# Bonus term of a WKV scan: four 32-column products, put on the diagonal of the score matrix, with a reordered step

## The edit

- **Bonus.** `usel` grows from 2 to 32 columns per channel group. Four products, one per group, use `usel` as weights in four 32-column tiles and let all 256 tokens of PY move, so the sums come out with heads on partitions, in X0. ACT copies them to SBUF (`turned_bonus`, in a5). Between k chunk 2 and level 2 two products with 8 picked columns of the identity turn them back, tokens on partitions, into 16 columns of L (`dg`). After the accept of level 4 DVE copies them through a diagonal mask onto the diagonal of `within` (`place_bonus`), so the values products include the bonus. POOL's product with V, ACT's copy L485 and DVE's y_front go. ACT squares y from PSUM and copies y to SBUF; PY is no longer the square's buffer.
- **Waits.** Level 0 no longer waits for the bonus copy; the bonus waits for the g gate, as it writes X0; k chunk 2 waits for the copy out of X0. wd2 goes to L and no longer waits for y.
- **Coefficients.** The a1 product moves ahead of level 5 and into X0, its tanh into a5 and ahead of the second copies; ACT makes both copies of group 0 first; lower_g moves behind mix 1.
- **Order.** PE: r 0, mix 0, r 1, mix 1, values 0, wd1, values 1, mix 2. ACT: wide copy 6, R and aw earlier; the g tanh ahead of abs_sum 2 and of the normalised x (in step 2 ahead of the split of W_o too). DVE: rk ahead of mix 2; norm shift behind the g gate, except in step 2.
- **Level 1.** The masked copy runs over the same elements with the longer axis innermost.

The changed lines, cut: unchanged lines, declarations, one renumbered wait and the host's mask rows are left out.

```diff
@@ -94,7 +94,7 @@
-    sb("unused", [P, 2 * NC, T])
+    squares = sb("squares", [P, 2 * NC, T])
@@ -104,13 +104,12 @@
-    masks = sb("masks", [P, len(LEVELS) - 1, HALF // 2], I32)
-    usel = sb("usel", [P, NC, 2])
+    masks = sb("masks", [P, len(LEVELS) + 1, HALF // 2], I32)
+    usel = sb("usel", [P, NC, XD])
...
-    dg = sb("dg", [P, 2 * H])
@@ -136,6 +136,7 @@
+    turned_bonus = a5
@@ -223,7 +225,9 @@
-    ysq = PY[:, :, :].rearrange("p k t -> p (k t)").rearrange("p (b c) -> p b c", b=2)
+    ysq = squares[:, :, :].rearrange("p g t -> p (g t)").rearrange("p (b c) -> p b c", b=2)
+    dg = L[:, 2 * C - HALF // 2:2 * C - HALF // 2 + 2 * H]
+    diagonal = masks[:, len(LEVELS) - 1:len(LEVELS) + 1, :].rearrange("p n t -> p (n t)")
@@ -371,11 +375,6 @@
-                pool.wait_ge(bonus_ready, r + 1)
-                pool.wait_ge(v_ready, r + 1)
-                pool.tensor_tensor(PY[:, :, :].rearrange("p k t -> p (k t)").rearrange("p (g n) -> p g n", n=N),
-                                   V[:, :, :].rearrange("p b (h n) -> p (b h) n", n=N),
-                                   wide(dg[:, :].unsqueeze(2), [P, 2 * H, N]), ALU.mult).then_inc(bonus_v, 1)
@@ -428,24 +427,24 @@
-            for j in range(4):
+            stack_rows(0, 0)
+            stack_rows(0, 2 * D_MIX)
+            for j in range(1, 4):
...
+            act.wait_ge(a1_done, p + 1)
+            for quarter in range(4):
+                act.activation(a5[0:D_MIX, HALF * quarter:HALF * quarter + HALF],
+                               X0[D_MIX * quarter:D_MIX * quarter + D_MIX, C:C + HALF], ACT.Tanh).then_inc(a_tanh, 1)
...
-            for j in range(4):
+            for j in range(1, 4):
...
-            act.wait_ge(a1_done, p + 1)
-            act.wait_ge(stacked, 8 * (p + 1))
-            act.wait_ge(a_lo, 4 * p + 1)
-            for quarter in range(4):
-                act.activation(a4[0:D_MIX, HALF * quarter:HALF * quarter + HALF],
-                               X1[D_MIX * quarter:D_MIX * quarter + D_MIX, 2 * T:2 * T + HALF], ACT.Tanh).then_inc(a_tanh, 1)
...
-                act.activation(stack[at:at + D_MIX, 4, :], a4[0:D_MIX, :], ACT.Copy).then_inc(g_stacked, 1)
+                act.activation(stack[at:at + D_MIX, 4, :], a5[0:D_MIX, :], ACT.Copy).then_inc(g_stacked, 1)
@@ -465,7 +464,7 @@
-            act.wait_ge(A_part, 5 * (r + 1))
+            act.wait_ge(diag_ready, r + 1)
@@ -476,13 +475,11 @@
+            if t_:
+                act.wait_ge(bonus_turned, r + 1)
+                act.activation(turned_bonus[:, :], X0[:, C:C + 2 * T], ACT.Copy).then_inc(bonus_out, 1)
...
-            if t_:
-                act.wait_ge(bonus_done, r + 1)
-                if r > 0:
-                    act.wait_ge(bonus_v, r)
-                act.activation(dg[:, :], L[:, 0:2 * H], ACT.Copy).then_inc(bonus_ready, 1)
@@ -517,6 +514,9 @@
+                if last_levels(q, r):
+                    x["bias_q"](0)
+                accept_wide(r, 6)
@@ -524,37 +524,35 @@
-            if t_:
-                if last_levels(q, r):
-                    x["bias_q"](0)
-                accept_wide(r, 6)
-            if f:
-                abs_sum(p, 1)
-            if last_projections(p, q):
-                act.wait_ge(k_done, PAIRS)
-                x["split_weight"]("q")
-            if t_:
-                act.wait_ge(y_ready, r + 1)
-                act.activation(ysq, y[:, :, :], ACT.Square).then_inc(y_squared, 1)
-            if f:
-                hi(p, 1)
-            if q == 0:
-                split_weight("g")
...
+            if f:
+                act.wait_ge(wd1_done, p + 1)
+                if p > 1:
+                    act.wait_ge(wd2_done, p - 1)
+                act.activation(aw[p % 2][:, :], L[:, 0:T], ACT.Tanh).then_inc(aw_ready, 1)
+                abs_sum(p, 1)
+            if last_projections(p, q):
+                act.wait_ge(k_done, PAIRS)
+                x["split_weight"]("q")
+            if t_:
+                act.wait_ge(y_done, r + 1)
+                act.activation(ysq, X2[:, :].rearrange("p (b c) -> p b c", b=2), ACT.Square).then_inc(y_squared, 1)
+                if r > 0:
+                    act.wait_ge(x1_out, 16 * r)
+                act.activation(y[:, :, :].rearrange("p b c -> p (b c)"), X2[:, :], ACT.Copy).then_inc(y_ready, 1)
+            if f:
+                hi(p, 1)
+            if q == 0:
+                split_weight("g")
...
-            if f:
-                act.wait_ge(wd1_done, p + 1)
-                if p > 1:
-                    act.wait_ge(wd2_done, p - 1)
-                act.activation(aw[p % 2][:, :], L[:, 0:T], ACT.Tanh).then_inc(aw_ready, 1)
@@ -565,7 +563,7 @@
-                                   X2[:, :].rearrange("p (b k t) -> p k b t", b=2, k=NC)[:, k, :, :], ACT.Exp,
+                                   L[:, :].rearrange("p (b k t) -> p k b t", b=2, k=NC)[:, k, :, :], ACT.Exp,
@@ -573,7 +571,6 @@
-                    act.wait_ge(bonus_v, q)
@@ -594,6 +591,12 @@
+            if s_:
+                act.wait_ge(g_done, q + 1)
+                if q > 0:
+                    act.wait_ge(z_gated, q)
+                act.activation(S[:, :, :].rearrange("p k t -> p (k t)"), X0[:, :], ACT.Tanh, scale=0.5).then_inc(g_tanh, 1)
+            if f:
@@ -601,11 +604,6 @@
-            if s_:
-                act.wait_ge(g_done, q + 1)
-                if q > 0:
-                    act.wait_ge(z_gated, q)
-                act.activation(S[:, :, :].rearrange("p k t -> p (k t)"), X0[:, :], ACT.Tanh, scale=0.5).then_inc(g_tanh, 1)
@@ -630,9 +628,13 @@
-                pe.wait_ge(stacked, 8 * p + 5)
+                pe.wait_ge(a_tanh, 5 * (p + 1))
+                pe.wait_ge(stacked, 8 * p + 2)
...
+                pe.wait_ge(stacked, 8 * p + 6)
+                pe.wait_ge(a_lo, 4 * p + 2)
+            elif j == 2:
@@ -690,11 +692,14 @@
-                pe.wait_ge(bonus_ready, r + 1)
-            if i == 1:
+            if i == 0:
+                pe.wait_ge(ew_ready, NC * (r + 1))
+                if r > 0:
+                    pe.wait_ge(A_wide, 4 * r)
+            elif i == 1:
...
-            elif i > 1:
+            else:
@@ -722,15 +727,10 @@
-                if r + 1 < PAIRS:
-                    pe.wait_ge(aw_ready, r + 2)
-                if r > 0:
-                    pe.wait_ge(A_wide, 4 * r)
-                for b in range(2):
-                    for k in range(NC):
-                        mm = pe.matmul(L[:, H * b + 2 * k:H * b + 2 * k + 2], PY[:, k, T * b:T * b + T], usel[:, k, :],
-                                       start=True, stop=True)
-                mm.then_inc(bonus_done, 1)
+                pe.wait_ge(g_ready, r + 1)
+                for k in range(NC):
+                    mm = pe.matmul(X0[XD * k:XD * k + XD, C:C + 2 * T], usel[:, k, :], PY[:, k, :], start=True, stop=True)
+                mm.then_inc(bonus_turned, 1)
@@ -755,11 +755,17 @@
-                pe.wait_ge(bonus_ready, PAIRS)
...
+            if t_:
+                pe.wait_ge(bonus_out, r + 1)
...
+                pe.wait_ge(A_part, 5 * r + 1)
+                for b in range(2):
+                    mm = pe.matmul(dg.rearrange("p (a b k) -> p b a k", a=2, b=2)[:, b, :, :], turned_bonus[:, T * b:T * b + T],
+                                   ident[:, :].rearrange("p (k m) -> p m k", m=XD)[:, 0:2, :], start=True, stop=True)
+                mm.then_inc(bonus_done, 1)
@@ -791,51 +797,42 @@
+                if s_:
+                    pe.wait_ge(k_ready, q + 1)
+                for k in range(NC):
+                    for quarter in range(4):
+                        mm = pe.matmul(X0[D_MIX * quarter:D_MIX * quarter + D_MIX, C:C + HALF], w1[:, k, 4 * D_MIX:5 * D_MIX],
+                                       xf[0][:, k, HALF * quarter:HALF * quarter + HALF], start=k == 0, stop=k == NC - 1)
+                mm.then_inc(a1_done, 1)
...
-            if f:
-                pe.wait_ge(a_tanh, 5 * p + 1)
-                for k in range(NC):
-                    for quarter in range(4):
-                        mm = pe.matmul(X1[D_MIX * quarter:D_MIX * quarter + D_MIX, 2 * T:2 * T + HALF], w1[:, k, 4 * D_MIX:5 * D_MIX],
-                                       xf[0][:, k, HALF * quarter:HALF * quarter + HALF], start=k == 0, stop=k == NC - 1)
-                mm.then_inc(a1_done, 1)
...
+            if s_:
+                if f:
+                    pe.wait_ge(a_tanh, 5 * p + 1)
+                channel_major("r", X1, 0)
...
+                mix(p, 0, X0)
...
-                    pe.wait_ge(k_ready, q + 1)
-                mix(p, 0, X0)
-            if s_:
-                if f:
-                    pe.wait_ge(a_tanh, 5 * (p + 1))
-                channel_major("r", X1, 0)
-            if f:
+                    channel_major("r", X1, 1).then_inc(r_done, 1)
...
-                pe.wait_ge(A_part, 5 * (r + 1))
+                pe.wait_ge(diag_ready, r + 1)
...
-            if s_:
+            if s_ and not f:
...
-            if t_:
```

(87 more changed lines are left out.)

3 lines of the change are left out of this document (1 added, 2 removed).

## The program it belongs to

```python
xx = shift(x) - x                                   # x is the normalised input here
a = tanh((x + xx * maa_x) @ maa_w1)                 # 5 x 32 coefficients per token
xw, xk, xv, xr, xg = x + xx * (maa_j + a_j @ maa_w2_j)   # five mixed inputs
r, k, v = xr @ W_r.T, xk @ W_k.T, xv @ W_v.T
g = silu(xg @ W_g.T)
w = time_decay + tanh(xw @ decay_w1) @ decay_w2
def step(S, inp):                                   # per head of 64 channels
    kv = k_t[..., :, None] * v_t[..., None, :]
    y = einsum('bhj,bhji->bhi', r_t, S + u[None, :, :, None] * kv)
    return d_t[..., None] * S + kv, y               # d = exp(-exp(w))
out = x + (headnorm(y) * g) @ W_o.T
```

## Where the time went without the edit

| | |
|---|---|
| time, median of 3 runs | 974.75 us (973.49 to 980.55) |
| the profiled execution | 979.77 us, its span 977.6 us |
| busy in the span | PE 850.1, DVE 764.0, ACT 494.8, POOL 148.7 us |
| mean granted clock | 0.935 |
| transfers | 72.62 MB, mean 74 GB/s |

### One profiled run, no edit

One profiled execution on the slowest core, in us unless ns is written; L12 is line 12 of the kernel. 1 busy time (PEld: TensorE's weight loads), 2 busy tenths in 40 slices (PEclk: granted clock), 3 DMA queues, 4 the chain that ended last, 5 costly groups with the idle time before them and its releaser, 6 DMA issues.

```text
span 977.6 us, 23429 instructions
## 1 busy us (share of the span) xinstructions
PE 850.1 (87%) x9913; PEld 689.9 (71%) x9930; DVE 764.0 (78%) x1205; ACT 494.8 (51%) x719; POOL 148.7 (15%) x210
## 2 busy tenths in 40 slices
PE   2368789898898988989898989999999976989996
PEld 1267778787787877878778878888888854445553
DVE  4768867878778787787747666988889899899984
ACT  3455254343553435535144334544355346889994
POOL 3000102011020110201010200000000123334331
PEclk9678789899999999999988999999999988999999
DMA  9412101102011020110504033033311421322221
GB/s 221 128 46 64 45 12 60 41 24 87 12 54 47 17 94 13 50 29 14 205 2 158 17 131 102 7 131 129 129 54 74 163 67 44 108 87 97 99 69 40
DMA packets 36968, 72.62 MB, mean 74 GB/s; under 512 B 6466, under 2 KB 7234, under 8 KB 35850
## 3 DMA queue, kind: packets, MB, share of 16 engines
q1 hardware_dynamic: 35754, 68.16, 21.1%
q0 software_dynamic: 1120, 3.10, 1.3%
HBM read 57.63 MB, written 12.58 MB: 72 GB/s over the span
## 4 chain that ended last, share of the span: by engine, by line
PE 39%; DVE 10%; issue 4%; POOL 1%; ACT 1%; DVEq 0%; POOLq 0%; ACTq 0%
PE P L62 5%; PE P L63 4%; PE P L64 4%; PE S L2197 4%; PE P L2187 4%; DVE E L1782 2%; PE S L715 2%; PE S L1643 2%; PE S L1630 1%; PE S L1645 1%; PE S L2174 1%; PE S L1597 1%; PE S L1598 1%; PE S L1602 1%; DVE rec L1788 1%
## 5 line engine op out<-in xcount | busy, mean ns | idle before, releaser
L715 PE MATMUL S<-R,K 64*64 64x32 f32 x3072 | 61.2, 229 | 23.1 <-DVE K L1009 13.0
L715 PEld LDWEIGHTS S<-R,K 64*64 64x64 f32 x3072 | 55.2, 144 | 32.6 <-issue 27.3
L380 POOL TENSOR_TENSOR sm<-sm,mhalf 128x16 f32<-128x16 f32 x8 | 30.6, 3828 | 270.2 <-DVE sm L1056 270.2
L2187 PE MATMUL P<-wq,xqT 128*128 128x512 bf16 x240 | 63.5, 385 | 2.5 <-ACT xqT L2116 1.2
L2197 PE MATMUL S<-wq,hqT 128*128 128x512 bf16 x255 | 60.9, 384 | 5.2 <-ACT hqT L2130 5.2
L963 DVE TENSOR_TENSOR xf<-P,xx 128x1024 f32<-128x1024 f32 x40 | 48.9, 1223 | 17.2 <-PE P L642 17.2
L1006 DVE TENSOR_TENSOR R<-R,D 128x256 f32<-128x256 f32 x96 | 41.4, 431 | 25.5 <-PE S L715 25.4
L1782 DVE TENSOR_SCALAR E<-S,upper 128x2048 f32<-128x2048 f32 x16 | 37.6, 2350 | 24.5 <-PE S L1630 24.3
L1788 DVE RECIPROCAL rec<-S 128x512 f32<-128x512 f32 x16 | 53.6, 3352 | 2.3 <-PE S L1645 2.2
L642 PE MATMUL P<-stack,w2s 98*128 98x256 f32 x160 | 32.5, 335 | 24.5 <-DVE xf L963 11.0
L1456 ACT ACTIVATE E<-E 128x2048 f32<-128x2048 f32 x16 | 30.6, 1914 | 43.7 <-DVE E L1782 43.7
(11 more groups left out here) (289 smaller groups left out, 2751.5 us busy)
## 6 DMA issues: line engine op xcount, KB each, us to landing
wch<-in_wff SPq DMA_DIRECT2D x32, 256.0 KB, 3.2
cwch<-in_wff SPq DMA_DIRECT2D x8, 1024.0 KB, 6.4
xt<-in_x SPq DMA_DIRECT2D x8, 512.0 KB, 5.6
y<-in_x SPq DMA_DIRECT2D x8, 512.0 KB, 3.9
out<-y SPq DMA_DIRECT2D x8, 512.0 KB, 3.7
cxt<-out SPq DMA_DIRECT2D x8, 512.0 KB, 4.3
ct<-in_ctx SPq DMA_DIRECT2D x8, 512.0 KB, 5.3
cxr<-out SPq DMA_DIRECT2D x8, 512.0 KB, 7.0
```

The source lines that it names most:

```text
L715: mm = pe.matmul(ps[half_rows(side), par, b, k, :], K[head_rows(par), r % 2, at:at + HALF], right_tokens(par, g, side, i), start=True, sto ...
L2187: pe.matmul(Hp[:, cols], xqT[t % 2][:, k, :], w1q[:, k, cols], start=k == 0, stop=False)
```

## Expected

PE sets the pace except for its waits, 6.4 us in a full step. Five full steps -29.5, step 3 -2.6, steps 9 and 10 -2.2 each: -36.5 us, from 974.75 to 938; range 926 to 958, forecast's own 932 to 947.

## Timing with the edit

The edit saved 3.6% of the run time.

| | before | after |
|---|---|---|
| median | 974.12 us (972.33 to 980.55, 4 runs) | 939.88 us (939.16 to 941.02, 4 runs) |
| profiled execution, its span | 979.77, 977.6 us | 939.22, 937.4 us |
| busy in the span: PE, DVE, ACT, POOL | 850.1, 764.0, 494.8, 148.7 us | 827.8, 760.2, 504.8, 126.8 us |
| mean granted clock | 0.935 | 0.967 |

The ratio is 0.9638 (95% interval 0.9592 to 0.9684): 34 us less, where 36.5 less and 938 were predicted.

What follows compares the result with a forecast made beforehand.

Steps and rivals of the forecast that it cites:

- Front of a step: Steps 4 to 8, up to level 1: shift without POOL contention -1.7 us, low part 3 earlier -1.6; sum -3.3 a step.
- the front does not move: Rival: low part 3 held longer on ACT, or the shift slow for another cause; -3.3 lost in five steps, 955; chance 0.20.
- The middle: Six steps, around mix 0: waits of 1.1 and 1.6 us go, +0.5 between levels 5 and 6, clock -0.8; sum -3.0.
- The clock: Full steps: low stretch after mix 0's waits gives back 0.8 us (0 to 1.7); the one behind level 1 stays.
- the clock stays up: Rival: the low stretch behind level 1 goes too, at most 1.7 us in six steps, about -10: 928; chance 0.16.
- Level 1's masked copy: DVE, level 1: the reordered copy falls from 1.30 to 0.71 us; PE's k chunk covers it, so 0 in time.
- Step 10: Last step of the first block: bonus -1.2 + 0.4, contention on L1006 -1.0, rest of bonus copy -0.4; sum -2.2 us.
- Step 9: Step without a front wait: bonus -1.2 + 0.4, and the 1.41 us wait for L1030 goes; sum -2.2 us.
- Steps 2 and 3: Step 3 gains -2.6 us from middle and turned sums; step 2's order and middle cancel to 0, bounds -3 and +3.
- Bonus products: PE, start of a step: sixteen records of 1.84 us become four products side by side, 0.65 us, bound 1.84.
- turned sums: PE, in front of level 2: two products turning the bonus sums back cost +0.4 us per step, bounds 0.2 and 0.9.
- diagonal copy: DVE, between levels 4 and 5: 1.4 us, at most 2.6, hidden in a 1.9 wait; rival that it dominates: 985, chance 0.06.

Runs made afterwards that it cites:

- the first two runs: On the kernel before: POOL's product cut to 2 of 64 columns, 961.77 us (0.983); g tanh earlier and norm shift behind the g gate, 962.71 us (0.987).
- the three profiles: The changed kernel unaltered, measured first and then twice more beside other runs: 939.88, 936.9 and 937.24 us.
- the three parts together: Kernel before with POOL's product cut to 2 of 64 columns, g tanh earlier with norm shift behind the gate, and the coefficients' part: 934.18 us, 0.9558.
- the fastest run: Changed kernel with level 1's copy and step 2's order as before, and ACT making xg's high half right behind the g tanh: 916.94 us, 0.9403.
- runs of two: Changed kernel with level 1's masked copy in its old order, two adjacent elements at a time: 933.66 us, 0.9546.
- the next run: Changed kernel with level 1's copy in its old order and, in step 2 alone, the g tanh back behind the split of W_o: 927.4 us, 0.9489.
- the front order: Kernel before with g tanh ahead of weight sum and normalised x, and norm shift behind the g gate, step 2 as before: 962.71 us, 0.987.
- the short POOL product: Kernel before with POOL's product of bonus and V cut to 2 of each head's 64 columns: 961.77 us, 0.983.

## Review

### Why the prediction was right, point by point

**Front of a step.** Right in place and size: level 1 came 7.15 us into the step (7.5 forecast), the shift at 1.22, low part 3 held by ACT's half copy. The rival that the front does not move is refuted by the first two runs.

**The middle.** Right in sum: -3.0 a step forecast, -3.0 with this part alone. The new wait ahead of level 6 is 0.5 to 0.7 (0.5 forecast). The clock gave back 1.6 to 1.8 and not 0.8, and a wait of 0.8 ahead of the values, which the sum did not have, took that away again in the part alone; in the changed kernel that wait is gone.

**The clock.** The term that was mis-sized. I let the first low stretch of the earlier trace rows stand, because a wait of about 1.9 would remain ahead of level 1. A wait of 1.4 did remain, but in 8 of the 15 full steps of the three profiles (53.6 to 54.0 us) the clock stays at 1.00 over it; each of the two front parts alone can end that stretch. With 3.7 us of waits ahead of level 1 it came in all 15 full steps (before, the coefficients alone, the copy alone), with 2.0 in one of ten, with 1.4 in 7 of 15, and in none of the five steps of the three parts together (0.3 left) or of the fastest run (no such wait left). So fewer waits end it, but not in strict order of their sum, and what decides it in a single step is open. A full step so fell by 7.8 at full clock, and by 5.6 to 7.0 where one stretch still fell low; 5.9 were forecast. Over the five steps that is 6.7 more than the sum had (4.2 and 7.0 in the other two profiles). The rival "the clock stays up" was thus right in about half of the steps; its total of 928 was not reached, for that and for what follows.

**Level 1's masked copy.** The step that failed by sign: "should fall from 1.30 to 0.71". I took the length of the innermost axis for what sets the price. The rows that I had, runs of four 0.71 and runs of two 1.30, speak of adjacent elements, and turned round there are none: 2.47. "PE's k chunk at the low clock covers it: 0" failed as well, 0.8 in a step at full clock, since the same change had made DVE the later engine there.

**Step 10.** -2.2 forecast, +2.4 measured (0.9 and 2.6 in the other two profiles): the wait of 3.1 on `cxl` was not in the sum. With the old order of the copy that wait is 1.9, so the copy carries 1.2 of it. The slow product of the earlier trace rows did fall from 1.39 to 0.43, but with POOL's product cut alone the step is no shorter (64.3 against 63.4), so its 1.0 was not seen as time. The clock moves this step by more than any of these: 62.4 at 0.97 with runs of two, and 68.2 at 0.87 in the next run, whose step 10 has the same code.

**Step 9.** -2.2 forecast, -8.2 here (-5.2 and -8.1): the step had a mean clock of 0.88 before and has 0.97 to 1.00 now. The sum had a part of PE's waits and no clock: it left out the 4.0 us in which PE stands among the levels' products for no wait that the profile shows, and the low clock behind them. The changed kernel has none of that in two profiles and 2.4 in the third; why is open, and nothing in the change was meant to do it, so this part of the gain is luck.

**Steps 2 and 3.** The sum was right (-2.6, -3.2 measured), but by luck, as two larger terms than I gave it cancel: step 2's order costs 4.9 where I allowed 3, and the coefficients' part alone has step 4 begin at 153.2, where it began at 161.9 before and at 158.3 with only the copy turned: 5 to 8.7 sooner, of which I had counted 2.6 and some of step 2.

**Bonus products, turned sums, diagonal copy.** Right: 0.64 (0.65 forecast), 0.51 (0.4), and 1.36 (1.4) with DVE idle 0.42 behind it (0.5 by the sum). The group of four products in the timeline, and the diagonal copy by source (least, median, longest in ns):

```profile
212.44 0.64 PE L732 MATMUL P<-PY,usel 128*32 128x256 f32 x8
```

```profile
L1036 DVE COPY_PREDICATED A<-masks,S x8: 1292/1362/1371, 126.0 to 498.8; 128x1024 f32<-128x1024 int32 x8
```

PE's transposes follow the group at 213.01, so a drain for the change of tiling does not show.

**The tail of a step.** Right: from the first v product to the next step it is 19.1 us, against 19.0 before.

**The rest of the kernel.** It took 4.9 us longer in the profile shown, with nothing in it changed. Its length is about 389 us or about 394 in every profile here: 389.1 before, 389.2 with the front order, 394.6 with the short POOL product; the changed kernel had 394.0, 389.2 and 394.1. So this is no part of the change. The two lengths go with the granted clock in all thirteen profiles: from 240 to 260 us behind the cut it is 0.83 or 0.84 in the six long ones and 0.89 to 0.91 in the seven short ones, and from 280 to 300 it is 0.91 and 1.00. Why it falls in the one place or the other was not tried.

### What to carry to other kernels

Before a masked or strided access is turned, look at how many elements lie side by side in each order, not at the length of the innermost axis. A cover (work of one engine that hides another's) found in the kernel before has to be looked at again for the kernel after: the same copy was free where PE was later and cost two thirds of its extra time, in a step at full clock, where DVE had become later. And when a wait is shortened, look for the next engine's order at once: one ACT copy moved into idle time gave 1.5 us a step, as much as a whole part of this change.
